# Unread products placed in four waits of the tensor engine, in the first batch and the last junction of a two-block transformer kernel

## The chip, the cores and the metric

One core of one Trainium2 chip. The metric is the device time of one execution in microseconds (us); lower is better. The engines are called by the names of the profile: PE (the tensor engine), DVE (vector), ACT (scalar), POOL (GpSimd), SP (the queue that issues most transfers). The granted clock of PE has two levels in the profile, 1.00 (2.4 GHz) and 0.50 (1.2 GHz).

## The reference

Two blocks over x of shape (4, 512, 128), each an attention and a feed-forward net side by side on the layer norm of x.

```python
x = L0_attn_x
xn = _layernorm(x, axis=-1)
x = x + _L0_attn_ref(xn, ...) + _L0_ffn_ref(xn, w_gate, w_up, w_down)
xn = _layernorm(x, axis=-1)
x = x + _L1_attn_ref(xn, w_qkv, w_out, b_out) + _L1_ffn_ref(xn, g1, g2, ...)
```

Block 0: causal attention with 16 heads of width 8 and rotary embedding, and a gated net of width 384. Block 1: a hierarchical attention with 16 heads of width 64, and a branch that itself holds a small causal attention (RMS norm, a projection to 64, 16 heads of width 4, rotary embedding) and a mixture of 8 experts of width 256, of which each token takes two.

## The kernel before

Each of the four batches is 512 tokens as 4 tiles of 128 (T = 4). The program of every engine is written by hand in the same order: `junction(None, first)`, `head(first)`, then three times `rest`, `junction`, `head`, and at the end `rest`, `junction(b, None)`, `last(b)`. Engines meet by semaphores alone. PSUM has 8 banks; a plan made ahead (`product_plan`) gives each group of products its bank, and `product(...)` on PE waits until that bank has been read empty ("drained").

- `junction` turns and projects the next batch's xn (`rope`, `feed`, `v0`) and ends the small attention of the old batch: `up1`, an RMS norm on DVE and POOL, `turn4(b, "tT", ...)` (the four tiles of `ao` turned by PE as products with `ident`), the router's logits, and the first experts.
- `head` runs block 0 from the second `feed` on: 64 groups of `scores_q` for the row maxima (`maxima_step`; the first waits for `stack_in`, the transfers that lay out `qs` and `ks`), `attention(b, 0)`, the output projection `out0`, then the second layer norm on DVE and POOL, `turn4(b, "xn1T")`, an RMS norm, `turn4(b, "hT")`, the projection `c` (`h1T` to 64 columns), `rope` 2 (64 rows contracted, 4 instructions) and `v1`.
- `rest` runs the hierarchical attention and the small one. Its first products are `project`, line 1790.
- The experts of the batch before (`expert`, lines 1647 and 1660) are laid by `beside(moe, place, expert)` into the places of `head` where PE would wait. In the first batch `moe` is None and there are none; in the last junction there is no next batch (`after` is None), so `rope`, `feed` and `v0` are left out.

A float32 product is two matmul instructions in the trace, a bf16 product one.

Of the kernel before, what the change touches and what calls it, by code (L numbers as in the profile page):

```python
# [82 lines left out]

MAX1_SHARE = (0, 0, 0, 0, 0, 4, 4, 4, 4, 4, 4, 4, 4)
MAX_FROM, MAX_TO = 4, 6
BANK, PLACES = 4, 12


# [356 lines left out]
def build(nc, dram, out):  # L445
    ctx = ExitStack()
    with ctx:
        def sb(name, shape, dt=F32):
            return ctx.enter_context(nc.sbuf_tensor(name, shape, dt))

        psum = ctx.enter_context(nc.psum_tensor("psum", [P, 8, N], F32))
# [13 lines left out]
        zeros = sb("zeros", [P, N], BF16)  # L465
        scratch = sb("scratch", [P, 40])
        idle = sb("idle", [P, 2])
        ident_b = sb("ident_b", [P, P], BF16)
# [117 lines left out]
        def nth(s, b, k):  # L586

            assert k + s[2] > 0
            return s[0], b.count(s[1], k + s[2])
# [6 lines left out]
        def drain(b, *key):  # L596

            place, use, _, _ = PLANS[b.section][0][key]
            return drained[place][0], b.plan_count(1, place, use + 1)
# [8 lines left out]
        def ends(b, *key):  # L608

            return filled[PLANS[b.section][0][key][0]][0], 1  # L610
# [5 lines left out]
        def bank(b, *key):  # L616

            place, use, _, _ = PLANS[b.section][0][key]
            if place >= BANK:
                return place - BANK  # L620
            return 2 * place + (use % 2 if key[0] in RING else 0)
# [17 lines left out]
        def beside(moe, place, do):  # L639

            for item in BESIDE.get(place, []) if moe else []:
                do(moe, *item)
# [852 lines left out]
        def _(pe):  # L1495
# [4 lines left out]
            def product(b, *key):  # L1500

                used.setdefault((b.section, b.reg), []).append(key)
                for place, n in room(b, *key):

                    if n > seen.get((b.section, b.reg, place), -1):
                        pe.wait_ge(drained[place][0], b.plan_count(1, place, n + 1))
                        seen[b.section, b.reg, place] = n
                return bank(b, *key)

            def turn4(b, name, src, ready, n0):  # L1510

                k = product(b, name)
                for t in range(T):
                    pe.wait_ge(*nth(ready, b, n0 + t + 1))
                    ins = pe.transpose(psum[:, k, t * P:(t + 1) * P], src[:, t, :], ident)
                ins.then_inc(*ends(b, name))
# [154 lines left out]
            def rope(b, k, swap):  # L1671

                bk = product(b, "rope", k) if swap == 0 else bank(b, "rope", k)
                ins = pe.matmul(psum[:, bk + swap, :], w["qk0"][:, 2 * k + swap, :], xnT[:, :],
                                start=True, stop=True)
                if swap == 1:
                    ins.then_inc(*ends(b, "rope", k))

            def feed(b, f):

                bk = product(b, "ffn", f)
                for k, name in enumerate(("gate", "up")):
                    ins = pe.matmul(psum[:, bk + k, :], w_f[name][:, f * P:(f + 1) * P], xnT[:, :],
                                    start=True, stop=True)
                ins.then_inc(*ends(b, "ffn", f))

            def junction(b, after):
                if after and not b:
                    turn4(after, "xnT", xn, xn_done, 0)
                if after:  # L1690
                    pe.wait_ge(*drain(after, "xnT"))
                    rope(after, 0, 0)
                if b:
                    turn_ao(b, 1)
                if after:
                    rope(after, 0, 1)
                if b:
                    k = product(b, "up1")
                    pe.wait_ge(*drain(b, "aoT", 1))
                    for t in range(T):  # L1700
                        ins = pe.matmul(psum[:, k, t * P:(t + 1) * P], aoT[0:64, t * P:(t + 1) * P],
                                        w["up1"][:, :], start=True, stop=True)
                    ins.then_inc(*ends(b, "up1"))
                if after:
                    rope(after, 1, 0)
                    rope(after, 1, 1)
                    feed(after, 0)
                if b:
                    turn4(b, "tT", ao, h_done, T)
                if after:  # L1710
                    k = product(after, "v0")
                    for t in range(T):
                        ins = pe.matmul(psum[:, k, t * P:(t + 1) * P], xnT[:, t * P:(t + 1) * P], w["v0"][:, :],
                                        start=True, stop=True)
                    ins.then_inc(*ends(after, "v0"))
                if b:
                    k = product(b, "logit")
                    pe.wait_ge(*drain(b, "tT"))
                    for t in range(T):
                        ins = pe.matmul(psum[:, k, t * EXPERTS:(t + 1) * EXPERTS], hT[:, t * P:(t + 1) * P],  # L1720
                                        w["router"][:, :], start=True, stop=True)
                    ins.then_inc(*ends(b, "logit"))
                    beside(b, "start0", expert)
                    beside(b, "start1", expert)

            def head(b, moe):
                beside(moe, "gate", expert)
                for f in range(1, FC0):
                    feed(b, f)
                beside(moe, "ffn", expert)  # L1730
                for n in range(AHEAD[0]):
                    maxima_step(b, 0, n)
                    beside(moe, ("max", n), expert)

                def down(t):
                    for f in range(FC0):
                        pe.matmul(psum[:, bank(b, "out0"), t * P:(t + 1) * P], wide[:, L0_AT + f, t * P:(t + 1) * P],
                                  w_f["down"][:, f * P:(f + 1) * P], start=(t == 0 and f == 0), stop=False,
                                  skip_group_check=True)

                def down_first():
                    product(b, "out0")
                    pe.wait_ge(*drain(b, "ffn", FC0 - 1))
                    down(0)
                attention(b, 0, down_first)

                bk = bank(b, "out0")
                down(1)
                turn_ao(b, 0)
                down(2)  # L1750
                down(3)
                pe.wait_ge(*drain(b, "aoT", 0))
                for t in range(T):
                    ins = pe.matmul(psum[:, bk, t * P:(t + 1) * P], aoT[:, t * P:(t + 1) * P], w["o0"][:, :],
                                    start=False, stop=True, skip_group_check=True)
                ins.then_inc(*ends(b, "out0"))
                beside(moe, "out0", expert)
                beside(moe, "norm1", expert)
                beside(moe, "rms1", expert)
                pe.wait_ge(in_rest[0], 16 * len(REST))  # L1760
                turn4(b, "xn1T", xn1, xn1_done, 0)
                beside(moe, "xn1T", expert)
                turn4(b, "hT", ao, h_done, 0)
                beside(moe, "hT", expert)
                bk = product(b, "c")
                pe.wait_ge(*drain(b, "hT"))
                pe.matmul(psum[0:64, bk, :], w["down1"][:, :], h1T[:, :], start=True, stop=True)\
                    .then_inc(*ends(b, "c"))
                beside(moe, "c", expert)
                bk = product(b, "rope", 2)  # L1770
                pe.wait_ge(*drain(b, "c"))
                for swap in range(2):
                    ins = pe.matmul(psum[:, bk + swap, :], w["qk1"][:, swap, :], cT[0:64, :], start=True, stop=True)
                ins.then_inc(*ends(b, "rope", 2))
                bk = product(b, "v1")
                for t in range(T):
                    ins = pe.matmul(psum[:, bk, t * 64:(t + 1) * 64], cT[0:64, t * P:(t + 1) * P], w["v1"][:, :],
                                    start=True, stop=True)
                ins.then_inc(*ends(b, "v1"))
                beside(moe, "v1", expert)  # L1780
# [226 lines left out]
```

## Time and profile before

| | |
|---|---|
| time, median of 3 runs | 990.03 us (988.39 to 990.64) |
| profiled execution | 985.9 us, of it 984.0 us span |
| PE busy | 879.0 us (89%) |
| DVE, ACT, POOL busy | 555.4, 465.4, 171.3 us |
| mean granted clock of PE | 0.979 |
| chain that ended last | PE 69%, DVE 14%, ACT 6%, POOL 4%, issue 4%, DMA 2% |

The busy time of PE includes the pipeline's end of each product, so two neighbours overlap in it; the distance from one start to the next is what a product costs in a dense stream. The clock of the records is told only from the first change that the profile noted, at 21.37 us, onward.

### The profile page before, as it was taken

What the parts mean: (1) busy time and instruction counts of PE and PEld (TensorE: products, weight loads), DVE (VectorE), ACT (ScalarE), POOL (GpSimd) and SP (SyncE); (2) the same over time, 40 slices, a digit from 0 to 9 for tenths busy, and PEclk for the clock granted to TensorE, in tenths of its full rate; (3) what the DMA queues carried; (4) which work ended last, traced back from release to release, by engine and by line L of the source; (5) the groups of instructions that cost most, each with busy time, mean ns of one, the idle gap of its engine ahead of it and who ended that gap; (6) DMA issues with size and microseconds to landing.
All of it is one profiled execution on the core that took longest, in us unless ns stands there. A gap on an engine that the chain in (4) does not pass through costs nothing.

```text
span 984.0 us, 22848 instructions
## 1 busy us (share of the span) xinstructions
PE 879.0 (89%) x9320; PEld 536.5 (55%) x9368; DVE 555.4 (56%) x1533; ACT 465.4 (47%) x842; POOL 171.3 (17%) x327
## 2 busy tenths in 40 slices
PE   4489689899999999899999999999999999989797
PEld 2145366566554666647454556656555566656555
DVE  4472346664595445673777255765668354665344
ACT  1245276543335467553315657644324647655221
POOL 3000265011000154300100045301100026500100
PEclk9799699999999999999999999999999999999899
DMA  7400010000400020000400011000220001000000
GB/s 278 132 2 15 8 43 2 3 2 12 55 1 2 1 56 19 3 2 2 61 5 3 1 40 35 3 2 2 36 30 2 3 18 46 3 2 2 1 0 11
DMA packets 22743, 23.30 MB, mean 24 GB/s; under 512 B 5232, under 2 KB 21488, under 8 KB 22128
## 3 DMA queue, kind: packets, MB, share of 16 engines
q1 hardware_dynamic: 20192, 19.42, 8.8%
q10 hardware_dynamic: 2448, 2.43, 0.8%
q8 instruction: 74, 1.21, 0.5%
q14 instruction: 29, 0.24, 0.1%
HBM read 9.26 MB, written 1.05 MB: 10 GB/s over the span
## 4 chain that ended last, share of the span: by engine, by line
PE 69%; DVE 14%; ACT 6%; POOL 4%; issue 4%; DMA 2%; ACTq 1%; SPq 0%; DVEq 0%; POOLq 0%
PE psum L1647 11%; PE psum L1557 8%; PE psum L1523 7%; DVE maxima L1256 7%; PE psum L1542 5%; PE psum L1790 5%; PE psum L1660 5%; PE psum L1857 3%; PE psum L1596 3%; PE psum L1824 2%; PE psum L1545 2%; PE psum L1798 2%; PE psum L1526 2%; PE psum L1587 2%; PE psum L1566 2%
## 5 line engine op out<-in xcount | busy, mean ns | idle before, releaser
L1256 DVE TENSOR_REDUCE maxima<-psum 128x1 f32<-128x128 f32 (+3 forms) x512 | 229.1, 484 | 84.0 <-PE psum L1526 83.0
L918 ACT ACTIVATE probs<-psum 128x1024 f32<-128x1024 f32 (+3 forms) x256 | 173.5, 705 | 166.2 <-PE psum L1545 164.8
L1523 PE MATMUL psum<-ks,qs 128*128 128x128 bf16 (+3 forms) x512 | 144.9, 307 | 37.1 <-DVE maxima L1256 19.3
L1647 PE MATMUL psum<-hT,w_w 128*128 128x512 f32 x256 | 124.5, 610 | 1.7 <-DVE wide L1354 1.3
L1542 PE MATMUL psum<-qs,ks 128*128 128x256 bf16 (+3 forms) x512 | 109.9, 300 | 9.1 <-DVE maxima L1256 3.7
L1523 PEld LDWEIGHTS psum<-ks,qs 128*128 128x128 bf16 x512 | 49.2, 97 | 120.3 <-DVE maxima L1256 81.7
L1526 PE MATMUL psum<-hidden,ident_b 128*128 128x128 bf16 x512 | 108.2, 220 | 0.0
L1557 PE MATMUL psum<-probs,v_aug 128*12 128x512 f32 (+3 forms) x1024 | 93.1, 436 | 0.0
L759 POOL TENSOR_TENSOR var_eps<-mv,w_eps 128x4 f32<-128x4 f32 x8 | 1.6, 202 | 463.1 <-DVE mv L1198 463.1
L1076 ACT ACTIVATE a_bd<-sT 32x256 f32<-32x256 f32 x192 | 78.8, 410 | 2.3
L1660 PEld LDWEIGHTS psum<-w_w,wide 128*128 128x128 f32 x512 | 64.2, 192 | 24.0 <-issue 19.4
L1790 PE MATMUL psum<-xn1T,w_qkv 128*128 128x512 f32 x128 | 68.8, 640 | 8.8 <-ACT v_h L1049 8.8
L1660 PE MATMUL psum<-w_w,wide 128*128 128x128 f32 x512 | 69.4, 279 | 3.7 <-issue 3.7
L1545 PE MATMUL psum<-hidden,ident_b 128*128 128x128 bf16 x512 | 69.5, 219 | 0.0
L1647 PEld LDWEIGHTS psum<-hT,w_w 128*128 128x128 f32 x256 | 44.2, 193 | 42.0 <-issue 32.2
L1545 PEld LDWEIGHTS psum<-hidden,ident_b 128*128 128x128 bf16 x512 | 47.4, 98 | 24.9
L1526 PEld LDWEIGHTS psum<-hidden,ident_b 128*128 128x128 bf16 x512 | 50.6, 99 | 16.5 <-issue 12.6
L1857 PE MATMUL psum<-a_bd,v_h 128*64 128x128 f32 (+3 forms) x1024 | 59.6, 259 | 0.0
L1542 PEld LDWEIGHTS psum<-qs,ks 128*128 128x128 bf16 x512 | 39.9, 98 | 30.9 <-ACT probs L918 14.8
L1857 PEld LDWEIGHTS psum<-a_bd,v_h 128*64 128x64 f32 x1024 | 50.1, 138 | 11.7 <-issue 8.2
L949 ACT ACTIVATE xn<-psum 128x512 f32<-128x512 f32 x32 | 19.1, 597 | 70.1 <-PE psum L1647 70.1
L949 ACT ACTIVATE wide<-psum 128x512 f32<-128x512 f32 x32 | 19.0, 594 | 64.7 <-PE psum L1647 64.7
(153 smaller groups left out, 1243.1 us busy)
## 6 DMA issues: line engine op xcount, KB each, us to landing
w_w<-in_w SPq DMA_DIRECT2D x3, 1024.0 KB, 8.7
qs<-parts SPq DMA_DIRECT2D x48, 64.0 KB
ks<-parts SPq DMA_DIRECT2D x36, 64.0 KB
w_qkv<-in_qkv SPq DMA_DIRECT2D x1, 1536.0 KB, 6.8
qs<-parts SPq DMA_DIRECT2D x48, 32.0 KB
ks<-parts SPq DMA_DIRECT2D x48, 32.0 KB
x_sb<-in_x SPq DMA_DIRECT2D x4, 256.0 KB, 3.0
qs<-m_hi SPq DMA_DIRECT2D x64, 2.0 KB
```

The source lines that it names most:

```text
L918: act.activation(probs[:, n % P_RING, :, 0:width], psum[:, k:k + R, 0:width], ACT.Exp, scale=(1.0 / HD0, 1.0 / HD1 ** 0.5)[a])\
L1076: ins = act.activation(a_bd[rows, u % 2, :, rows], sT[rows, u % 2, :, :], ACT.Exp, scale=HDH ** -0.5)
L1256: dve.tensor_reduce(maxima[:, g % 2, at:at + 1], s, AX.X, ALU.max)\
L1523: pe.matmul(psum[:, k, 0:(t + 1) * P], qs[:, C * r + c, t * P:(t + 1) * P], ks[:, c, 0:(t + 1) * P], start=True, stop=True)
L1526: pe.matmul(psum[:, k, t * P:(t + 1) * P], ident_b[:, :], hidden[:, 0, :], start=False, stop=True, skip_group_check=True).then_inc(*ends(b ...
L1542: pe.matmul(psum[:, k + r, 0:N - kb * P], ks[:, c, kb * P:(kb + 1) * P], qs[:, C * r + c, kb * P:N], start=True, stop=True)
L1545: ins = pe.matmul(psum[:, k + r, 0:P], ident_b[:, :], hidden[:, 1, :], start=False, stop=True, skip_group_check=True)
L1557: ins = pe.matmul(psum[32 * j:32 * j + 12, k, kb * P:N], v_aug[:, kb, g * GH + j, :], probs[:, n % P_RING, r, 0:N - kb * P], start=(kb == ...
L1647: ins = pe.matmul(psum[:, k + i, :], w[("w1", "w3")[i]][:, e, fc * P:(fc + 1) * P], hT[:, :], start=True, stop=True)
L1660: ins = pe.matmul(psum[:, k, t * P:(t + 1) * P], wide[:, 2 * (e % 2) + fc, t * P:(t + 1) * P], w["w2"][:, e * FC1 + fc, :], start=(t == 0 ...
L1790: pe.matmul(psum[:, k, :], lhs, xn1T[:, :], start=True, stop=True).then_inc(*ends(b, *key))
L1857: ins = pe.matmul(to, v, rhs, start=(t == 0), stop=(level == LEVELS), skip_group_check=True)
```

## The change

A helper issues n products of a bf16 128 x 512 tile of zeros with `ident_b` into bank 2, which nobody reads and which carries no semaphore. It stands in four places: 42 of them ahead of the first batch's maxima, 18 ahead of its `xn1T`, 11 between `xn1T` and `hT`, and 15 ahead of `tT` in the last junction. The conditions `not moe` and `not after` leave the other batches alone.

```diff
+IDLE_BANK = 2
+IDLE_STACK, IDLE_NORM, IDLE_ROOT = 42, 18, 11
...
+            def keep_running(n):
+
+                for _ in range(n):
+                    pe.matmul(psum[:, IDLE_BANK, :], ident_b[:, :], zeros[:, :], start=True, stop=True)
...
                     feed(after, 0)
+                if not after:
+                    keep_running(IDLE_NORM - 3)
                 if b:
                     turn4(b, "tT", ao, h_done, T)
...
                 beside(moe, "ffn", expert)
+                if not moe:
+                    keep_running(IDLE_STACK)
                 for n in range(AHEAD[0]):
                     maxima_step(b, 0, n)
...
                 pe.wait_ge(in_rest[0], 16 * len(REST))
+                if not moe:
+                    keep_running(IDLE_NORM)
                 turn4(b, "xn1T", xn1, xn1_done, 0)
                 beside(moe, "xn1T", expert)
+                if not moe:
+                    keep_running(IDLE_ROOT)
                 turn4(b, "hT", ao, h_done, 0)
```

The order on PE in the first batch, around the two norms, before (`xn` in `w_ident,xn` is the second norm's result, `ao` there is `h`; `o_sb,w_down` is `c`, `xnT,w_qk` with x2 is `rope` 2):

```order
L1737 MATMUL psum<-f_down,wide 128x128 x6
L1754 MATMUL psum<-w_o,aoT 128x128 x4
L1515 MATMUL psum<-w_ident,xn 128x128 x4
L1515 MATMUL psum<-w_ident,ao 128x128 x4
L1767 MATMUL psum<-o_sb,w_down 64x512
L1773 MATMUL psum<-xnT,w_qk 128x512 x2
```

And after, on the same engine in the same place:

```order
L1750 MATMUL psum<-f_down,wide 128x128 x6
L1767 MATMUL psum<-w_o,aoT 128x128 x4
L1517 MATMUL psum<-zeros,ident_b 128x512 x18
L1524 MATMUL psum<-w_ident,xn 128x128 x4
L1517 MATMUL psum<-zeros,ident_b 128x512 x11
L1524 MATMUL psum<-w_ident,ao 128x128 x4
L1784 MATMUL psum<-o_sb,w_down 64x512
L1790 MATMUL psum<-xnT,w_qk 128x512 x2
```

Nothing changed its place; 18 products stand ahead of the first turn and 11 ahead of the second, and `c` and `rope` 2 follow with nothing between them.

The order on PE in the last junction before, from `up1` (`w_up,aoT`) over `tT` and the logits (`w_router,hT`) to the first experts:

```order
L1640 MATMUL psum<-w_ident,ao 128x128 x4
L1701 MATMUL psum<-w_up,aoT 128x128 x4
L1515 MATMUL psum<-w_ident,ao 128x128 x4
L1720 MATMUL psum<-w_router,hT 128x8 x4
L1647 MATMUL psum<-hT,w_w 128x512 x6
```

And after, there:

```order
L1649 MATMUL psum<-w_ident,ao 128x128 x4
L1710 MATMUL psum<-w_up,aoT 128x128 x4
L1517 MATMUL psum<-zeros,ident_b 128x512 x15
L1524 MATMUL psum<-w_ident,ao 128x128 x4
L1731 MATMUL psum<-w_router,hT 128x8 x4
L1656 MATMUL psum<-hT,w_w 128x512 x6
```

Only the 15 products are new. The orders of the other engines are as before.

## Rows read from the trace of the kernel before

**Rows 1.** The waits of PE: waited for, us in total, times, longest.

```profile
PE psum L1515 <- DVE xn L1202: 17.5, 2, 13.4
PE psum L1523 <- DMA ks<-parts: 11.0, 1, 11.0
PE psum L1515 <- DVE ao L1224: 6.2, 2, 3.5
```

**Rows 2.** Stretches of the span: length, busy us by engine (instructions), PEclk, DMA.

```profile
103.30:120.35 17.05, 12.72 (x26) 5.98 (x26) 4.86 (x18) 3.38 (x6) 3.59 (x10) 0.50 0.00 1
130.60:134.00 3.40, 3.40 (x82) 2.82 (x82) 1.80 (x5) 2.23 (x6) 1.01 (x2) 0.50 0.21 52
921.90:925.90 4.00, 1.88 (x14) 1.38 (x12) 1.08 (x3) 0.60 (x1) 0.00 (x0) 1.00 0.03 6
925.90:936.14 10.24, 6.46 (x17) 4.03 (x18) 4.03 (x34) 2.40 (x4) 2.48 (x3) 0.50 0.00 0
```

**Rows 3.** The timeline of PE around the first maxima: start us, busy us, idle before.

```profile
30.12 1.02 PE L1683 MATMUL psum<-xnT,f_up 128*128 128x512 f32 x2
42.12 0.29 PE L1523 MATMUL psum<-ks,qs 128*128 128x128 bf16 x1 [10.98 <-DMA ks<-parts]
...
42.31 0.63 PE L1523 MATMUL psum<-ks,qs 128*128 128x512 bf16 x1
42.74 0.31 PE L1526 MATMUL psum<-hidden,ident_b 128*128 128x128 bf16 x1
...
45.67 0.23 PE L1523 MATMUL psum<-ks,qs 128*128 128x128 bf16 x1 [0.15 <-DVE maxima L1256]
...
47.26 0.23 PE L1523 MATMUL psum<-ks,qs 128*128 128x128 bf16 x1 [0.21 <-DVE maxima L1256]
```

**Rows 4.** The timeline of PE in the first batch, from the second norm into `rest`.

```profile
102.89 1.15 PE L1515 MATMUL psum<-w_ident,xn 128*128 128x128 f32 x4 [4.03 <-DVE xn L1202]
...
106.66 1.14 PE L1515 MATMUL psum<-w_ident,ao 128*128 128x128 f32 x4 [2.62 <-DVE ao L1224]
...
108.73 1.94 PE L1767 MATMUL psum<-o_sb,w_down 128*64 128x512 f32 x2 [0.93 <-ACT o_sb L1016]
...
111.44 3.75 PE L1773 MATMUL psum<-xnT,w_qk 64*128 64x512 f32 x4 [0.77 <-ACT xnT L1019]
...
114.98 1.81 PE L1777 MATMUL psum<-w_v,xnT 64*128 64x64 f32 x8
...
116.72 5.59 PE L1790 MATMUL psum<-xn1T,w_qkv 128*128 128x512 f32 x8
...
129.54 1.12 PE L1790 MATMUL psum<-xn1T,w_qkv 128*128 128x512 f32 x2 [1.90 <-ACT v_h L1049]
```

**Rows 5.** The timeline of PE in the last batch, the same instructions.

```profile
799.75 1.04 PE L1767 MATMUL psum<-o_sb,w_down 128*64 128x512 f32 x2
...
802.64 1.98 PE L1773 MATMUL psum<-xnT,w_qk 64*128 64x512 f32 x4
804.46 1.00 PE L1777 MATMUL psum<-w_v,xnT 64*128 64x64 f32 x8
...
807.28 3.84 PE L1790 MATMUL psum<-xn1T,w_qkv 128*128 128x512 f32 x8
...
818.30 1.13 PE L1790 MATMUL psum<-xn1T,w_qkv 128*128 128x512 f32 x2 [1.90 <-ACT v_h L1049]
```

**Rows 6.** The timeline around the logits, in the junction ahead of the last and in the last.

```profile
702.45 1.03 PE L1720 MATMUL psum<-w_router,hT 128*128 128x8 f32 x8
...
928.81 1.09 PE L1515 MATMUL psum<-w_ident,ao 128*128 128x128 f32 x4 [3.54 <-DVE ao L1224]
...
930.77 1.84 PE L1720 MATMUL psum<-w_router,hT 128*128 128x8 f32 x8 [0.87 <-ACT hT L963]
...
935.05 0.20 ACT L886 ACTIVATE idle<-idle 128x1 f32<-128x1 f32 x1
...
936.26 0.60 ACT L949 ACTIVATE wide<-psum 128x512 f32<-128x512 f32 x1 [1.01 <-PE psum L1647]
```

## The prediction

> **What bounds the kernel now.** I read the page first: PE is busy for 879.0 of 984.0 us and holds 69% of the chain that ended last. So what shortens PE's own work, or the serial chains in which PE and another engine take turns, shortens the kernel; what fills a wait of PE with work of no use does not by itself. The list of PE's waits comes next [rows 1]: the longest single ones are 13.4 us for the first xn, before any of the new products, 11.0 us for the transfers of the first batch's ks, 4.03 us for the second norm, 2.62 us for h in the first batch and 3.54 us for h in the last junction [rows 3, 4, 6]. The last four are the four places of the change. The third view is the granted clock by stretches [rows 2]. It stood at 0.50, the 1.2 GHz level, from 103.30 to 120.35, from 130.60 to 134.00 and from 925.90 to 936.14, and also when the first maxima ran (start to start 0.43 us for a 512-wide bf16 product at 42.31 [rows 3]). Three of these four stretches begin in or just behind one of the filled waits. The reader is to see that the change can pay only there: in the work that PE did slowly after a wait.
>
> **Does the work fit the waits?** A 512-wide bf16 product costs 0.43 us start to start at the low clock [rows 3]; the float32 pairs run in 1.94 and 1.04 us at the two clocks [rows 4, 5], so I take half, 0.215 us, at the high one. The weight load of each product lies beside the product ahead of it.
> - 42 products: 9.0 us. The last feed's float32 pair starts at 30.12 and streams for some 0.86 us (its 1.02 with its tail), so they run from about 31.0 to 40.0; the stack lands at 42.12 [rows 3]. 2.1 us stay free, and behind them the first maxima.
> - 18 products: 3.9 us in a wait of 4.03 us [rows 4]. The turn behind them waits for DVE, which needs nothing from PE. It fits with 0.1 to 0.3 us to spare.
> - 11 products: 2.4 us in a wait of 2.62 us [rows 4]; fits.
> - 15 products: 3.2 us in a wait of 3.54 us [rows 6]; fits.
> All are costed at nothing because the cover is a wait that another engine or a transfer ends. If it is short by a few tenths, that is what it costs, since the turns behind are on the chain. No other engine waits for the new products, and bank 2 has been drained at all four places, so they add no wait of their own. Their price if the cover is gone is the slower rival below.
>
> **What it gives back, at the high clock.**
> 1. First maxima. Eight groups took 45.67 - 42.12 = 3.55 us, the next four 47.26 - 45.67 = 1.59 us [rows 3], so eight would take 3.18: 0.37 us gained. More there is not, because DVE's maxima set that pace.
> 2. The first batch's chain from h to `rest`, step by step. The turn: its four products are paced by DVE and only the last one's length counts, between 0 and half of 1.14 us; I take 0.2. `c`: 1.94 against 1.04, 0.90. `rope` 2: 3.75 against 1.98, 1.77. `v1`: 1.81 against 1.00, 0.81. The first products of `rest` to the one that waits for v_h: 129.54 - 116.72 = 12.82 us here, 818.30 - 807.28 = 11.02 us in the last batch, 1.80 [rows 4, 5]. The other batches have experts laid between these steps and the high clock throughout, with the same 1.90 us wait at the end of the stretch; so the 1.80 isn't swallowed by it. Sum 5.48 us. Behind it PE's chain goes on as in the other batches, so I let all of it pass to the end.
> 3. The last junction. The turn again 0.2. The logits 1.84 against 1.03, 0.81 [rows 6]. They release the routing on DVE, that releases ACT's exponential and its table load, free at 935.25 and then 1.0 us earlier, at 934.25. The first expert pair, 1.7 us at the high clock, would be ready at about 933.3; so ACT, which started it at 936.26 when PE was done, starts it at 934.25: 2.0 us gained, and the experts' loop behind it shifts with it.
>
> All held: 0.37 + 5.48 + 2.0 = 7.85 us.
>
> **Where the clock could fall again.** The change fills the four long waits, not the gaps of 0.93 and 0.77 us around `c` [rows 4], nor the one ahead of the logits. What the engine does from 106 to 115 us is thin: a turn, one pair into 64 columns, then products that contract 64 rows. Before, the clock didn't rise while PE ran such products without a break from 111.44 to 116.72; it rose 3.6 us into the full products of `rest` [rows 2, 4]. It fell at 925.90 although PE had been busy for 1.88 of the 4.00 us ahead [rows 2], and it fell at 130.60 behind a wait that the last batch has as well without a fall, so the moment of the fall is partly chance. I charge for this a quarter of term 2, 1.3 us: **a gain of 6.5 us**. Against the profiled execution's 985.9 us this is 979.4; the median of the runs is 4.1 us above the profiled one, and on it the forecast is 990.03 - 6.5 = 983.5 us.
>
> The Trainium skill ("TensorE: Matmul & The Clock Gate", Part 1) says that the clock is gated down by default and set by how busy the engine has been recently. By that rule products of zeros keep it up as well as any, the sum is the one above, and the slower rival below falls away. The trace has no product of zeros alone, so no row here shows it.
>
> **The rivals.**
> - *The clock falls again in the unfilled gaps* (chance 0.32, in one of the two chains or in both). In both: term 1, then in the first batch 1.1 us earlier at `rope` 2, of which half is left when the clock rises with the full products at about 120; in the last junction the turn and part of the logits, some 0.5. Sum 0.4 + 0.55 + 0.5 = 1.5 us, 988.5. In the last junction alone: 0.4 + 5.5 + 0.5 = 6.4, 983.6; in the first batch alone: 0.4 + 0.55 + 2.0 = 3.0, 987.0. For it speaks the thin work; against it, that PE enters the gaps from full work.
> - *The chance fall at 130.60 doesn't come back.* PE was busy for all 3.40 us there at half the clock [rows 2], worth up to 1.7 us. With all else held this gives 7.85 + 1.7 = 9.6, 980.5. It can as well newly come. I count it inside the forecast's case.
> - *Nothing changes* (0.08): something else ends each chain at the same time, for example ACT in `rest`. Against it stands the equal 11.02 us. 990.
> - *Slower: products of zeros don't hold the clock, and run at 0.43 us* (0.07). One mechanism: the gate follows the data's activity. Then 31.0 to 35.0 would be high as now and the remaining 23 of the 42 products take 10.0 us, to 45.0: 2.9 us past the stack. The 11 would start at 103.9 and take 4.7 us, to 108.6, 1.8 us past the end of the turn now, less its tail; the 15 would take some 5.6 us from 925.1, to 930.7, 1.7 us over. Sum 6.4 us, 996.4. It decides from the point where 10 of the 42 run slowly, for that eats the 2.1 us left free.
>
> **How the numbers follow.** The forecast's case has a chance of 0.53, with its own range 980.5 to 986. The whole range goes from 980.3 (with the chance fall gone) to 988.6 (both chains fall again); what lies above is no change and slower, 0.15, and a little below. A measurement of this kernel tells about 0.2%, 2 us, from no change. Faster by more: the forecast's case and most of the first rival, 0.81. Within: nothing changes and the worst of the first rival, 0.12. Slower: 0.07.
>
> **What would show it.** In the profile after: the clock at 1.00 through 31 to 45 us, 103 to 113 and 925 to 936. Start to start of the new products 0.215 us. The waits of PE for xn, for h and for ks shrink to a few tenths, the one for ks to about 2 us. `c` 1.04, `rope` 2 1.98, the logits 1.03 us. From the start of `rest`'s first product to the one that waits for v_h 11.0 us. The clock at 0.50 in any of these stretches would show the first rival, and new products at 0.43 us the slower one. A turn that starts later after its last input than 0.1 us would show that a fill is too long.

## The result, and the profile after

The changed kernel takes 982.25 us (median of 6 runs, 979.56 to 986.31) against 989.31 us before (6 runs, 988.39 to 990.64; the first three of them gave the 990.03 of the forecast): 7.1 us less, ratio 0.993 with a 95% interval of 0.9907 to 0.9954. The forecast was 6.5 us less. The profiled execution took 979.56 us with a span of 977.7 us; mean granted clock 0.996 (before 0.979).

The waits of PE after, which answer to [rows 1] (the one for the first xn stays, 13.4 us before and 13.5 now; those for the second norm and for h have left the top of the list):

```profile
PE psum L1524 <- DVE xn L1206: 13.5, 1, 13.5
...
PE psum L1532 <- DMA ks<-parts: 3.7, 1, 3.7
```

The clock by stretch after, for [rows 2] (columns as there: the length, the busy time of PE, of its weight loads, of DVE, ACT and POOL, then the granted clock, the share of the DMA engines and GB/s). The first row is the wait for ks with the 42 products in it:

```profile
31.00:40.30 9.30, 9.25 (x42) 4.02 (x41) 0.69 (x1) 2.08 (x3) 0.00 (x0) 1.00 0.56 113
45.35:48.77 3.42, 3.36 (x16) 1.44 (x16) 3.12 (x8) 0.00 (x0) 0.00 (x0) 0.50 0.02 5
103.30:113.60 10.30, 8.15 (x32) 3.64 (x31) 3.70 (x18) 1.87 (x3) 3.59 (x11) 1.00 0.00 0
113.62:117.03 3.41, 3.41 (x8) 1.80 (x8) 1.66 (x3) 0.94 (x3) 0.00 (x0) 0.50 0.00 0
921.10:927.30 6.20, 4.96 (x28) 2.85 (x28) 2.50 (x14) 0.69 (x1) 2.48 (x3) 1.00 0.00 0
```

Before, the clock was at 0.50 from 103.30 to 120.35 and from 925.90 to 936.14; now it is at 1.00 through both chains but for the 3.4 us from 113.62. The first row shows that products of zeros hold it: they were all that PE did for 9.3 us.

The timeline of PE in the first batch after, for [rows 4]:

```profile
99.86 3.83 PE L1517 MATMUL psum<-zeros,ident_b 128*128 128x512 bf16 x17
103.74 1.09 PE L1524 MATMUL psum<-w_ident,xn 128*128 128x128 f32 x4
104.67 2.54 PE L1517 MATMUL psum<-zeros,ident_b 128*128 128x512 bf16 x11
107.60 0.97 PE L1524 MATMUL psum<-w_ident,ao 128*128 128x128 f32 x4 [0.39 <-DVE ao L1228]
109.50 1.04 PE L1784 MATMUL psum<-o_sb,w_down 128*64 128x512 f32 x2 [0.93 <-ACT o_sb L1020]
111.31 1.95 PE L1790 MATMUL psum<-xnT,w_qk 64*128 64x512 f32 x4 [0.77 <-ACT xnT L1023]
113.11 1.33 PE L1794 MATMUL psum<-w_v,xnT 64*128 64x64 f32 x8
...
126.70 1.12 PE L1807 MATMUL psum<-xn1T,w_qkv 128*128 128x512 f32 x2 [1.79 <-ACT v_h L1053]
```

(One or two of the products are missing from a row's count, as records can be.) The turns start when DVE is ready; `c` takes 1.04 us for 1.94, `rope` 2 1.95 for 3.75. And in the last junction after, for [rows 6]:

```profile
924.67 0.83 PE L1524 MATMUL psum<-w_ident,ao 128*128 128x128 f32 x4 [0.21 <-DVE ao L1228]
926.37 1.03 PE L1731 MATMUL psum<-w_router,hT 128*128 128x8 f32 x8 [0.87 <-ACT hT L967]
929.95 0.58 ACT L953 ACTIVATE wide<-psum 128x512 f32<-128x512 f32 x1
```

From the turn to ACT's first silu 5.28 us, before 936.26 - 928.81 = 7.45.

### The profile page after: what moved, and what is told of

The parts are those of the page before. It is cut to its first block, busy times and chain, and to the rows that moved or that the text cites. A ratio compares the mean times of both kernels' runs of the same rounds, so it can differ in the third digit from the quotient of the medians.

```text
span 977.7 us, 22945 instructions
## 1 busy us (share of the span) xinstructions
PE 881.3 (90%) x9332; PEld 540.5 (55%) x9454; DVE 555.3 (57%) x1533; ACT 465.1 (48%) x842; POOL 171.2 (18%) x327
## 4 chain that ended last, share of the span: by engine, by line
PE 68%; DVE 14%; ACT 6%; issue 4%; POOL 4%; DMA 1%; ACTq 1%; SPq 0%; DVEq 0%; POOLq 0%
PE psum L1656 10%; PE psum L1566 8%; DVE maxima L1260 7%; PE psum L1532 7%; PE psum L1551 5%; PE psum L1807 5%; PE psum L1669 5%; PE psum L1874 3%; PE psum L1605 3%; PE psum L1535 2%; PE psum L1841 2%; PE psum L1554 2%; PE psum L1815 2%; PE psum L1575 2%; PE psum L1596 2%
## 5 line engine op out<-in xcount | busy, mean ns | idle before, releaser
L1532 PE MATMUL psum<-ks,qs 128*128 128x256 bf16 (+3 forms) x465 | 129.8, 299 | 25.7 <-DVE maxima L1260 15.3
L1551 PE MATMUL psum<-qs,ks 128*128 128x256 bf16 (+3 forms) x488 | 104.9, 296 | 11.1 <-DVE maxima L1260 5.2
L1656 PEld LDWEIGHTS psum<-hT,w_w 128*128 128x128 f32 x256 | 43.5, 190 | 41.5 <-issue 31.1
```

The lines of the kernel that those rows point to most:

```text
L1532: pe.matmul(psum[:, k, 0:(t + 1) * P], qs[:, C * r + c, t * P:(t + 1) * P], ks[:, c, 0:(t + 1) * P], start=True, stop=True)
L1551: pe.matmul(psum[:, k + r, 0:N - kb * P], ks[:, c, kb * P:(kb + 1) * P], qs[:, C * r + c, kb * P:N], start=True, stop=True)
L1656: ins = pe.matmul(psum[:, k + i, :], w[("w1", "w3")[i]][:, e, fc * P:(fc + 1) * P], hT[:, :], start=True, stop=True)
```

## The experiments

Each kernel is compared with the kernel before on its own chip: e1 to e4 on one chip, a_again, e5, e6 and e9 on a second, e7 and e10 to e12 on a third. The columns "us" and "before" are medians; the ratio is taken over all runs, so it can differ a little from that of the medians. "Clock" is the median of the mean granted clock over the timed runs; before has 0.974.

| kernel | us | before | ratio (95%) | clock |
|---|---|---|---|---|
| a_again, the change again | 983.48 | 988.63 | 0.9953 (0.9935 to 0.9971) | 0.991 |
| e1_no_stack | 984.49 | 987.60 | 0.9967 (0.9952 to 0.9982) | 0.984 |
| e2_stack_only | 986.96 | 987.60 | 0.9991 (0.9976 to 1.0007) | 0.981 |
| e3_norms_only | 983.56 | 987.60 | 0.9955 (0.9937 to 0.9973) | 0.981 |
| e4_last_only | 985.97 | 987.60 | 0.9987 (0.9969 to 1.0004) | 0.978 |
| e5_no_root | 986.26 | 988.63 | 0.9982 (0.9967 to 0.9997) | 0.986 |
| e6_gaps | 979.11 | 988.63 | 0.9905 (0.9889 to 0.9920) | 0.996 |
| e9_double_norms | 985.00 | 988.63 | 0.9968 (0.9952 to 0.9983) | 0.994 |
| e7_gaps_no_stack | 982.91 | 988.36 | 0.9923 (0.9896 to 0.9951) | 0.990 |
| e12_last_gaps | 985.54 | 988.36 | 0.9967 (0.9955 to 0.9979) | 0.981 |
| e10_more_gaps | 977.31 | 988.36 | 0.9889 (0.9870 to 0.9908) | 0.998 |
| e11_warm_start | 978.36 | 988.36 | 0.9893 (0.9874 to 0.9912) | 0.998 |

**Each fill by itself.** A fill is left out by issuing 0 products in its place; the cuts are abridged here.

```diff
# e1: without the first          e2: only the first
-  keep_running(IDLE_STACK)      -  keep_running(IDLE_NORM), (IDLE_ROOT), (IDLE_NORM - 3)
# e3: only 18 and 11             e4: only 15
-  (IDLE_STACK), (IDLE_NORM - 3) -  (IDLE_STACK), (IDLE_NORM), (IDLE_ROOT)
```

> The change without its first fill (42 products left out, the other three kept). Theory (the gain comes from the clock behind the second norm and in the last junction, the first fill gives almost nothing): faster than before by 6 to 8 us, like the whole change; ks lands near 42.1 us as before, and the clock is at 0.50 around the first maxima. Rival (the first fill is a part of the gain): slower than the whole change by over 1 us. Second rival (the first fill holds up the transfers of ks, which landed 1.9 us later in the changed kernel's profile): the wait for ks ends at about 42.1 here, and this kernel is 0.5 to 1.5 us faster than the whole change.

> Only the first fill (42 products ahead of the first maxima). Theory: within 0.5 us of before, since DVE's maxima set the pace behind the wait; ks lands by chance between 42 and 44 us. Rival (the products hold up the transfers): ks lands at about 44.0 again and the kernel is up to 1 us slower than before. Rival (the fill pays): 0.4 us or more faster, with the first maxima at clock 1.00.

> Only the 18 and 11 products around the second norm of the first batch. Theory: faster than before by 3 to 5.5 us; the clock stays 1.00 until at least 109 us and c and rope 2 take 1.04 and 1.98 us. Rival (the clock falls again in the unfilled gaps each time): 0.5 to 3 us, with rope 2 at 3.75 us.

> Only the 15 products of the last junction. Theory: faster than before by 1.5 to 2 us; logits 1.03 us instead of 1.84 and ACT's first silu 2.0 us earlier behind the turn of h. Rival (ACT or DVE ends that chain at the same time anyway): under 0.5 us.

Measured: 3.1, 0.6, 4.0 and 1.6 us faster. The fills at the second norm carry most of it and the last junction comes behind; by their times alone neither the first fill nor the last can be told from nothing (both intervals hold 1). e1 missed its theory of 6 to 8 us: it is 2.1 us short of what the whole change gains in a_again below, as its first rival says, though their intervals overlap. The transfers' rival falls by the landing of ks, at which the first maximum starts:

```profile
43.51 0.29 PE L1532 MATMUL psum<-ks,qs 128*128 128x128 bf16 x1 [12.10 <-DMA ks<-parts]
```

```profile
42.03 0.23 PE L1532 MATMUL psum<-ks,qs 128*128 128x128 bf16 x1 [0.52 <-DMA ks<-parts]
```

The first is e1, without the 42 products, the second e2, with them. Over all profiles ks landed between 41.8 and 43.5 us in the six without the fill and between 42.0 and 44.0 in the eight with it.

What the first fill is worth shows better in the traces than in the times. From the landing of ks to the start of `out0` (`w_o,aoT`), the six profiles without it took 55.2 to 56.1 us and the eight with it 54.2 to 54.7, about 1.2 us less on average and without overlap. The rows are before, before, and e2:

```profile
85.95 0.59 PE L1542 MATMUL psum<-qs,ks 128*128 128x512 bf16 x2 [0.76 <-DMA qs<-m_lo]
97.80 1.06 PE L1754 MATMUL psum<-w_o,aoT 128*128 128x128 f32 x8
```

```profile
96.29 1.06 PE L1767 MATMUL psum<-w_o,aoT 128*128 128x128 f32 x8
```

That is 97.80 - 42.12 = 55.68 us against 96.29 - 42.03 = 54.26 us. A part is won in the first sixteen groups (6.72 us before, 6.12 in e2 with the clock at 1.00 throughout). The rest is the wait of the first row, 0.7 to 0.9 us, which the profile puts down to a transfer into qs: it stands in five of the six profiles without the fill and in none of the eight with it. Why the fill removes it is open.

In e2 the clock had fallen at 29.96 for 3.4 us, behind the 2.80 us wait ahead of the third feed, so some of the 42 products ran slowly and ended at 41.5: the reserve of 2 us took it up. In e3's profile the path from the turn of h to the product that waits for v_h took 124.99 - 105.82 = 19.17 us, with a fall at 112.61; in e1's 126.00 - 108.44 = 17.56 us, without one. Before it was 129.54 - 106.66 = 22.88 us.

**The change again, without the 11, and doubled.**

```diff
# e5
-                    keep_running(IDLE_ROOT)
# e9
-IDLE_STACK, IDLE_NORM, IDLE_ROOT = 42, 18, 11
+...  keep_running(36) and keep_running(22) for 18 and 11, 15 in the last junction as before
```

> The changed kernel itself once more, on the same chip as its neighbours here. Theory: 5 to 7 us faster than before; the single executions spread over some 6 us because the clock falls at different moments in them. The low stretches of its profile lie elsewhere than in the first profile.

The change came out at 5.2 us faster, six runs from 980.74 to 986.0. Its profile shows what spreads them. The first fence is the clock around `up1` in the last junction, the second the timeline there:

```profile
914.40:918.39 3.99, 1.81 (x18) 0.99 (x17) 1.17 (x3) 1.20 (x2) 0.00 (x0) 1.00 0.01 2
918.39:925.20 6.81, 6.68 (x20) 3.46 (x21) 2.50 (x14) 0.00 (x0) 1.78 (x3) 0.50 0.00 0
```

```profile
918.52 2.04 PE L1710 MATMUL psum<-w_up,aoT 64*128 64x128 f32 x8 [0.78 <-ACT aoT L932]
920.50 5.72 PE L1517 MATMUL psum<-zeros,ident_b 128*128 128x512 bf16 x15
923.69 0.88 DVE L1228 TENSOR_SCALAR ao<-xn,rstd 128x128 f32<-128x128 f32 x4 [1.41 <-POOL rstd L765]
926.06 0.60 PE L1524 MATMUL psum<-w_ident,ao 128*128 128x128 f32 x4
927.53 1.03 PE L1731 MATMUL psum<-w_router,hT 128*128 128x8 f32 x8 [0.87 <-ACT hT L967]
```

Here the clock fell before the fill began, in the thin chain of the last turns of o and ao with its waits of 0.83, 0.70 and 0.78 us. Then `up1` took 2.04 us and most of the 15 products ran at 0.43 us. DVE's first tile of h was there at 923.9, but the turn could start only at 926.06, behind the fill. From `up1` to the logits it took 9.01 us, against 6.37 in the first profile after and 6.63 before. The overrun cost here 2.6 us, more than the 2.2 us that the last fill gives otherwise (e2, with a fall at the same place and no fill behind it, took 7.55). It isn't rare: of the eight profiles that have the 15 products and nothing in the gaps ahead of them, e1, a_again, e6 and e7 took 8.8 to 9.1 us here, e9, whose clock fell just after the fill began, 7.5, and only after, e4 and e5 6.37.

> The change without the 11 products between the turn of xn and the turn of h. Theory (the clock falls in that 2.62 us gap and then stays low through c, rope 2 and v1, because that work is too thin to raise it): slower than the whole change by 2 to 4 us, with c 1.94 and rope 2 3.75 us. Rival (the 18 products ahead are enough to carry it over): within 1 us of the whole change.

Measured 986.26, 2.8 us slower than a_again beside it, as the theory has it, though the two intervals just overlap. The clock in its profile, from the turn of xn on:

```profile
102.00:105.90 3.90, 1.14 (x5) 0.55 (x4) 2.46 (x15) 0.60 (x1) 1.88 (x4) 1.00 0.00 0
105.94:119.59 13.65, 11.93 (x23) 5.54 (x24) 2.90 (x7) 2.78 (x5) 1.67 (x7) 0.50 0.00 0
```

```profile
108.02 1.94 PE L1784 MATMUL psum<-o_sb,w_down 128*64 128x512 f32 x2 [0.93 <-ACT o_sb L1020]
110.73 3.75 PE L1790 MATMUL psum<-xnT,w_qk 64*128 64x512 f32 x4 [0.77 <-ACT xnT L1023]
```

The 18 alone don't carry it over the gap behind the turn of xn, and once down it stayed down for 13.65 us though PE was busy for 11.93 of them. In this profile the first theory holds step by step.

> The change with 36 and 22 products around the second norm instead of 18 and 11. Theory (the fills fit their waits with a few tenths to spare, and beyond that each product costs its 0.22 us in full): the turn of h starts 29 x 0.215 = 6.2 us later, less 0.4 us of slack, so 5.8 us slower than the whole change, about 1 us faster than before. Rival (something else, a transfer or DVE, ends that chain anyway): under 3 us slower than the whole change.

This one missed: 1.5 us slower than a_again, where 5.8 was expected. The number is the rival's, but not its mechanism, for nothing else ended the chain. In the profile the place itself cost about what was expected: from the first fill to the turn of h 110.06 - 97.11 = 12.95 us against 105.96 - 97.98 = 7.98 us in a_again, 5.0 us, and the spans of the two profiled executions differ by 5.1 us. But the medians lie only 1.5 us apart, with intervals that overlap. Its median clock is 0.994 against 0.991, so its runs had less low clock elsewhere; why is open.

**The gaps.** `keep_running(4)` ahead of `c`, `rope` 2 and the logits (e6; e7 without the 42); in e12 the last junction alone, with 3 each ahead of the last turn of o, the turn of ao and `up1`; in e10 all of these, 50 for 42, and 4 in `rest` of every batch; e11 adds a warm start and 11 ahead of the third feed. The cuts are abridged.

```diff
# e6, e7
                 turn4(b, "hT", ao, h_done, 0)
+                if not moe:
+                    keep_running(4)
...
# e12, e10
+                if not after:
+                    keep_running(3)
                 if b:
                     turn_ao(b, 1)
+                if not after:
+                    keep_running(3)
# e10
                 def project(key):
+                    if key == ("hqk", 1, 0, 1):
+                        keep_running(4)
# e11
+            pe.wait_ge(setup_dve[0], 2)
+            for _ in range(40):
+                pe.matmul(psum[:, IDLE_BANK, :], zeros[:, 0:P], zeros[:, :], start=True, stop=True)
             pe.wait_ge(in_first[0], 16 * len(FIRST))
...
```

> The change plus 4 products in each of three gaps left unfilled: between the turn of h and c, between c and rope 2, and ahead of the logits. Theory (the rest of the gain is lost by falls of the clock in these gaps): 0.5 to 2 us faster than the whole change, and no low stretch between 103 and 118 us or between 920 and 935 us. Rival (the gaps don't matter, the rest of the spread comes from elsewhere): within 0.5 us of it. If the products don't fit the gaps, c or rope 2 starts some tenths later.

Measured 979.11 us, 4.4 us faster than a_again beside it, more than expected, with intervals apart. The runs' clock speaks for fewer falls (0.996 against 0.991), but the profiled execution is the slowest of the six, with a_again's clock of 0.993, and doesn't show where the 4.4 us were won: its path from the turn of h to the product that waits for v_h took 17.71 us, a_again's 17.57. Its clock holds 1.00 from 103 to 122 us, and the products nearly fit (`rope` 2 starts 1.94 us after `c`, 1.81 in a_again):

```profile
103.00:122.00 19.00, 18.01 (x188) 9.57 (x191) 7.97 (x24) 6.87 (x13) 8.06 (x20) 1.00 0.05 14
```

In its last junction the clock fell at 919.13, ahead of the fill, as in a_again: the loss that the three gaps don't reach.

> The kernel with three gaps filled too (4 products ahead of c, of rope 2 and of the logits), without the 42 products ahead of the first maxima. Theory (the first fill is worth little, under 1 us, for DVE's maxima set the pace there): within 1 us of the kernel with the gaps filled, so about 8.5 us faster than before. Rival (the first fill is worth 2 us or more, as the run without it seemed to say): 7.5 us or less faster than before.

5.5 us faster than before by the medians, which would be the rival's. But in its six runs the time exceeds the span by 2.3 to 5.2 us, where it does so by about 1.9 in most runs of the other kernels; the ratio gives 7.6 us, and its interval (4.8 to 10.3 us) holds both theories. By times alone the worth of the first fill stays between nothing and some 2 us; the 1.2 us of the traces lie in between.

> Only the last junction is filled, but wholly: 3 products ahead of the last turn of o, of the turn of ao and of up1, the change's 15, and 4 ahead of the logits. Theory (the clock falls in some executions already ahead of the 15 products, which then run at 0.43 us and overrun their wait by some 2.4 us, so that the last fill by itself gained only 1.3 us): 2 to 3.5 us faster than before, no low stretch from 915 us to the experts. Rival (the overrun was chance and doesn't count in the median): 1 to 1.6 us faster, as with the 15 products alone.

2.8 us faster, where the 15 alone gave 1.6: the theory's side, though the intervals of the two overlap. Its profile has no low stretch from 910 us to the experts.

> All fills of the change, with 50 products instead of 42 ahead of the first maxima, the gaps ahead of c, rope 2, the logits, the last turn of o, the turn of ao and up1 filled, and 4 products ahead of the projection that waits for v_h in each of the four batches. Theory (what is left of the spread are the falls of the clock in these gaps): 11 to 13 us faster than before, single executions within 2 us of each other, mean clock at least 0.997. Rival (the added products cost as much as they save): no faster than the kernel with three gaps filled, 9.4 us faster than before.

977.31 us, 11.1 us faster than before and the best of all. Against e6 that is some 1.5 us more, each measured against before on its own chip, with intervals that overlap. Apart from one run at 980.48, its runs lie between 976.26 and 978.39, so the spread of 2 us was missed by one run; two of the six have a clock of 0.996, under the 0.997 expected. Its profiled execution has the clock at 1.00 from the first record to the end of the span. The product that waits for v_h:

```profile
122.18 1.03 PE L1517 MATMUL psum<-zeros,ident_b 128*128 128x512 bf16 x4
123.25 1.12 PE L1819 MATMUL psum<-xn1T,w_qkv 128*128 128x512 f32 x2
```

The same place is where the clock fell at 130.59 before; in other profiles it fell in the corresponding place of a later batch (812.57 in a_again, 584.62 in e6, 587.22 and 819.32 in e5).

> The same, and 40 products of zeros from about 1.3 us, while PE waits for the first xn, and 11 ahead of the third feed of the first batch. Theory (the first rope products ran at the low clock, 6.67 us for 8 instructions, until 21.4 us): those take 3.6 us, the maxima start 1 to 2 us earlier, 12 to 15 us faster than before. Rival (the transfers of ks and qs are bound by the queue behind the weights, so an earlier rope gives nothing): equal to the kernel without the warm start, ks still landing at 42 us or later.

```profile
1.22 10.90 PE L1678 MATMUL psum<-zeros 128*128 128x512 bf16 x40 [1.22 <-DVE zeros L1183]
14.00 1.01 PE L1524 MATMUL psum<-w_ident,xn 128*128 128x128 f32 x4 [1.88 <-DVE xn L1206]
15.79 5.36 PE L1686 MATMUL psum<-xnT,w_qk 128*128 128x512 f32 x8 [0.77 <-ACT xnT L959]
...
43.40 0.23 PE L1532 MATMUL psum<-ks,qs 128*128 128x128 bf16 x1 [2.35 <-DMA ks<-parts]
```

The rival holds: 978.36 us, the same as without it. The clock rose, fell again at 15.74 us (ahead of `rope`), and the 0.6 us won on `rope` (5.94 in e10) didn't move ks, which landed at 43.40.

## Why the prediction was right, point by point

- **The number.** The first six runs gained 7.1 us and those of a_again 5.2, with intervals that overlap, and the fills one by one 0.6 + 4.0 + 1.6 = 6.2: all lie around the 6.5 forecast. A part of that is luck, for term 1 was put too low and term 3 too high. In the two profiled executions the spans differ by 6.3 us: 3.8 from the turn of h to the product that waits for v_h, 1.3 in the fall at 130.60 that didn't come back, 2.2 in the last junction and behind it, less 0.95 by which `out0` started later.
- **The fit of the four fills.** The products cost 0.22 us each and lie where they were put. The turns waited 0.39 and 0.21 us for DVE, so the fills ended in time in the first profile. The step "costed at nothing" was too simple: it took the high clock for granted while the fill runs. Where the clock falls just ahead (a_again), 15 products take 5.72 us for 3.2 and overrun.
- **Term 1, the first maxima, 0.37 us.** Mis-sized. In the first profile the first eight groups took 47.20 - 44.02 = 3.18 us, just the forecast, but by luck: four ran at 1.00 in 1.35 us, then the clock fell at 45.35, behind the 3.71 us that the 42 products left open, and four took 1.83 us. With the clock at 1.00 throughout, eight groups take 2.93 us (e2). So the term was taken from the wrong four groups, and "more there is not" left out the wait for a transfer into qs at 85.95. Over the stretch from ks to `out0` the fill is worth about 1.2 us. ks landed 1.9 us later in this execution, by chance as e1 and e2 show; at `out0` 0.95 us of that delay were left.
- **Term 2, 5.48 us less 1.3.** Right in mechanism and nearly in size. From the turn of h to the product that waits for v_h: 22.88 us before, 17.57 in a_again with no fall, so 5.3; 19.10 in the first profile with one fall, at 113.62, so 3.8. The part from `rest`'s first product on took 123.53 - 112.39 = 11.14 us in a_again, for 11.0 forecast. The mean of such executions is what the deduction meant. e3 measures 4.0 us for these two fills.
- **Term 3, 2.0 us.** 2.17 us in the first profile (5.28 for 7.45), by the mechanism given: the logits 1.03 us, then ACT bound by its table load. Over the runs it gave less, 1.6 us (e4, not clear of nothing); that in some executions the clock falls ahead of the fill would explain it, as four of the eight profiles above show such a fall and a fifth one within the fill, but e4's own profile has none.
- **Falls in unfilled gaps.** The charge was 1.3 us, all in the first batch. The runs put more there and elsewhere: filling three gaps gives 4.4 us (e6 against a_again), filling all some 1.5 more (e10). That the first profile after met the forecast is due in part to the fall at 130.60, which it doesn't have: 132.51 against 136.69 us at the next product of the same kind, 1.3 us of the 4.2 gained by then.
- **The rivals.** The fall in the gaps is real but partial, an execution at a time. Zeros as a cause of a low clock are refuted by the first profile, whose 42 products ran at 1.00; a price came in another way, by the fall ahead of the fill.

## What to carry to other kernels

Work that nobody reads can pay where a serial chain of short steps follows a wait: here the wait was not shortened, but `c`, `rope` and the logits behind it ran at 2.4 GHz. Look for every place where PE is thinly used, short gaps between small products too: filling the long waits gained 5 to 7 us here, and the short ones 4 to 6 more. A fill that starts at 1.2 GHz takes twice as long, so leave it some reserve in its wait, as the 42 products had, or fill the gaps ahead of it too, as e12 did.

## What the runs showed of the hardware

- The low clock came in executions of one and the same kernel at different places: the kernel before ran from 984.7 to 992.4 us in 35 runs, with mean clocks from 0.969 to 0.979, and was slower at the lower ones: the median is 990.6 us of the runs up to 0.972 and 986.0 of those from 0.976 on. A difference of 2 us needs many runs or a look at the clock of each.
- The clock fell after PE had been busy for 1.81 of 3.99 us in steps with gaps under 0.9 us (a_again, 918.39), not only behind long waits, and after a fall it stayed low for 13.65 us of nearly unbroken but thin work (e5).
- Products of zeros raise the clock and hold it: 40 of them at the start took 10.90 us in e11, where all at the low clock would take 17.1 and all at the high one 8.6, and 42 of them ran at 1.00 for 9.3 us in the first profile after.
